# Where VectorE rounds the second layer's FFN weights: a new order and new places for 36 pieces of work

## The chip, the cores and the metric

One Trainium2 chip; the program runs on all 8 cores. Each core computes its own 4 of the 32 sequences (256 token rows, held as two tiles of 128) with the same weights, and nothing passes between cores. The time is device microseconds of the slowest core. TensorE (PE) multiplies, VectorE (DVE), ScalarE (ACT) and GpSimd (POOL) do the rest, SyncE (SP) issues nearly all transfers. Each engine takes its instructions in the written order and waits on semaphores.

## The reference, cut to what matters

Two decoder layers on x of shape (32, 64, 256). Layer 0: quantized self-attention, cross-attention, and a mixture of 64 experts with a shared one. Layer 1: causal attention, a latent cross-attention, and an FFN whose weights are rounded to fp8 before use:

```python
wq = w.astype(jnp.float8_e4m3fn).astype(x.dtype)      # _quantized_matmul: y = (x @ wq) * scale
gate = jax.nn.silu(_quantized_matmul(x, gate_w, gate_scale))
up   = _quantized_matmul(x, up_w, up_scale)
return _quantized_matmul(gate * up, down_w, down_scale)   # gate, up: 256 x 768; down: 768 x 256
```

## The kernel before, in words

**The expert loop.** The 66 experts (64, the shared one, one empty) are 33 pairs (PAIRS). For each pair p, PE computes gate and up (`expert_in`, L603, 12 matmuls), spreads the routing weights (`routing_in`, L613; L617 for the last pair), and multiplies back (`expert_out`, L629, 6 matmuls). In PE's order `expert_in(p+2)` and `routing_in(p+2)` stand ahead of `expert_out(p)`. ACT takes silu of the gate (L1004), makes the high fp16 half of pair p+5's weights (`split_hi`, a copy recorded at L796), and the high half of the hidden values (L796 too); POOL makes the low half of the hidden values (L1180). DVE multiplies by up (L1517) and by the routing weight (L1522), then makes the low half of the weights of pair p+5 (`split_lo`, L1235), which exists for p below 28 (AHEAD = 5). Behind pairs 9, 12, 19 and 22 (LATENT_AT) ACT also copies four small blocks into `kvd`. The sum of all pairs is added to x by DVE (L1529), from which the second layer starts.

**The rounding.** The three FFN matrices arrive as six chunks of 128x768 fp32 (FCHUNKS = 6): 0 and 1 hold gate, 2 and 3 up, 4 and 5 down. SP issues their loads among those of the expert weights, into slots of `wreg` that early pairs have left. DVE rounds each with six pieces, each one instruction over 128x768: `exponent` (L1491, bitwise and, fp32 in SBUF by a scalar), `step` (L1495, maximum and multiply by scalars), `add` (L1497) and `subtract` (L1499, two SBUF tensors each), `test` (L1501, fp16 by a scalar) and `guard` (L1503, two fp16 tensors). The pieces of one chunk wait for each other. `exponent` also waits for the chunk's load and for a slot to be free (`s2_done`, counted by `expert_out`). `ROUNDING` is the fixed order of the 36 pieces, and `round_to(n)` does all up to the n-th. In the kernel before, the order is exponent and step of all six chunks, then the other four pieces chunk by chunk. One piece stands at the end of each of pairs 19 to 30; the other 24 stand in the second layer, by `ROUND`: behind the norm that feeds the causal attention (`xT`), behind the copy of each tile's values (`v`, L1540), behind the causal score maxima (`probs`, L1224 and L1226), behind the division of its output (`y`, L1548 and L1551), behind the norm that feeds the latent attention (`q_xT`), behind the last sums of the latent softmax (`probs1`, L1567 and L1569), and between the two tiles of the last addition (`add`, within `moments`; L1585 adds a tile's output to x, L1208 takes its statistics).

**What the second layer waits for.** DVE's L1540 waits for PE's projection (L665), L1558 for the causal output (L506), the latent score maxima L1224 for PE's scores (L716), L1585 for the latent output (L745). Between them PE transposes (L353) and runs filler matmuls on zeros (L366, L369; `keep_warm`). POOL scales the latent probabilities (L1193, two of them close behind one another for the last tile). At the FFN, PE waits until all six chunks are ready (`f_ready`), then runs `ffn_in` (L772) and `ffn_out` (L780).

Of the kernel before, what the change touches and what calls it, by code (L numbers as in the profile page):

```python
# [23 lines left out]
DC = D // P  # L24
# [11 lines left out]
PAIRS = NE // 2  # L36
WCOLS = 2 * DC * P + D
# [3 lines left out]
FFN = 768  # L41
FC = FFN // P
AHEAD = 5
FCHUNKS = (2 * DC * FFN + FC * D) // WCOLS
FFN_SLOT, STEP_SLOT = 5, 5 + FCHUNKS
FFN_PAIR = 18

ROUNDING = [(what, c) for c in range(FCHUNKS) for what in ("exponent", "step")]
ROUNDING += [(what, c) for c in range(FCHUNKS) for what in ("add", "subtract", "test", "guard")]
ROUND = dict(xT=16, v=(20, 20), probs=23, y=26, q_xT=28, probs1=32, add=36)  # L50

STEPS = dict(qkv="g0:4 g1:5 t0 g2:4 t1 g3:5 t2 g4:4 t3", qk0="g5:5 t4", qk1="g6:4", s0="t5 g7:5", s1="t6 a0:4 t7 a1:5", p00="a2:4",
             p01="", p10="", y0="", p11="", y1="a3:5 a4:4 a5:5", yT="", out="a6:4 a7:5 n0:4 n1:5 n2:4 n3:5", xn="n4:4 n5:5", xout="n6:4 n7:5")
# [65 lines left out]
def b3(ap, n):  # L119
    return ap.unsqueeze(2).broadcast_to([ap.shape[0], ap.shape[1], n])  # L120
# [6 lines left out]
def g16(ap, n):  # L127
    return ap.rearrange("p (h d) -> p h d", d=n)
# [7 lines left out]
def count(layer, u, h):  # L136

    return 2 * (TILES * layer + u) + h + 1
# [8 lines left out]
def build(nc, x_in, ctx_in, consts, maskb, picks, l0w, router, experts, wproj, wout, wqrT, wkrT, wkcqT, wq,  # L147
          wkckv, woT, ffn_w, ffn_scale, down_scale, out):
    with ExitStack() as ctx:
# [6 lines left out]
        S = Signals(*(ctx.enter_context(nc.semaphore(name)) for name in SIGNALS))  # L156
# [95 lines left out]
        rstds = sb("rstds", [P, TILES])  # L252
        nhalf = sb("nhalf", [P, TILES])
        st = per_tile("st", sum(n for _, n in STATS))

        def stat(u):
            ends = [sum(n for _, n in STATS[:k + 1]) for k in range(len(STATS))]
            return Stats(*(st[u][:, end - n:end] for end, (_, n) in zip(ends, STATS)))
# [91 lines left out]
        def _(pe):  # L350
# [424 lines left out]
            def ffn_out(m):  # L775
                s = m % 3
                for k, h in enumerate((b_hi, b_lo)):
                    pe.wait_ge((S.f_h_hi, S.f_h_lo)[k], m + 1)
                    for u in TILE:
                        last = pe.matmul(acc[u], h[s][:, u * P:u * P + P], fw_d[:, m], start=(m == 0 and k == 0), stop=(m == FC - 1 and k == 1), skip_group_check=True)  # L780
                last.then_inc(S.f_s2, 1)

            keep_warm(WARM1["ffn"], 5)
            pe.wait_ge(S.b_done, TILES)
            pe.wait_ge(S.f_ready, FCHUNKS)
            for m in range(3):
                ffn_in(m)
            for m in range(FC):
                if m + 3 < FC:
                    ffn_in(m + 3)  # L790
                ffn_out(m)
# [405 lines left out]
        def _(dve):  # L1197
# [20 lines left out]
            def normalize(u):  # L1218
                return dve.tensor_scalar(xn[u], x[:, u], moment[:, u, 0:1], rstds[:, u:u + 1], ALU.subtract, ALU.mult)

            def less_max(o, u, h, scores, n, sub_done, ps=None):
                ps = psW[u] if ps is None else ps
                dve.wait_ge(scores, n)
                o.step((u, h), dve.tensor_reduce(half(T[u].rmax, h), g16(half(ps, h), SEQ), AX.X, ALU.max))  # L1224
                o.mine((u, h))
                dve.tensor_tensor(g16(half(E[u], h), SEQ), g16(half(ps, h), SEQ), b3(half(T[u].rmax, h), SEQ), ALU.subtract).then_inc(sub_done, 1)  # L1226

            def normed_lo(u, n, xT):
                dve.wait_ge(S.m_hi, n)
                dve.tensor_tensor(xT_lo[:, :, u * P:u * P + P], xT, xT_hi[:, :, u * P:u * P + P], ALU.subtract).then_inc(S.m_lo, 1)  # L1230

            def split_lo(p):
                dve.wait_ge(S.w_hi, p + 1)
                w = slot(p)
                dve.scalar_tensor_tensor(w16[:, w + WCOLS:w + 2 * WCOLS], stage[:, p % STAGES], WSCALE, w16[:, w:w + WCOLS],  # L1235
                                          ALU.mult, ALU.subtract).then_inc(S.w_lo, 1)
# [249 lines left out]
            def round_piece(what, c):  # L1486
                raw, step, test, w = ffn_raw[c], ffn_step[c], ffn_test[c], ffn_f16[c]
                if what == "exponent":
                    dve.wait_ge(ffn_loaded[c], 16)
                    dve.wait_ge(S.s2_done, STEP_SLOT + c + 1)  # L1490
                    r.step(("f", c), dve.tensor_scalar(step.bitcast(I32), raw.bitcast(I32), 0x7F800000, None, ALU.bitwise_and))  # L1491
                    return
                r.mine(("f", c))
                if what == "step":
                    r.step(("f", c), dve.tensor_scalar(step, step, F8MIN, F8STEP, ALU.max, ALU.mult))  # L1495
                if what == "add":
                    r.step(("f", c), dve.tensor_tensor(raw, raw, step, ALU.add))  # L1497
                if what == "subtract":
                    r.step(("f", c), dve.tensor_tensor(w, raw, step, ALU.subtract))  # L1499
                if what == "test":  # L1500
                    r.step(("f", c), dve.tensor_scalar(test, w, F8OVER, 0.0, ALU.mult, ALU.mult))  # L1501
                if what == "guard":
                    dve.tensor_tensor(w, w, test, ALU.add).then_inc(S.f_ready, 1)  # L1503
# [3 lines left out]
            def round_to(n):  # L1507
                while rounded[0] < n:
                    round_piece(*ROUNDING[rounded[0]])
                    rounded[0] += 1  # L1510

            for p in range(PAIRS):
                s = p % 2
                dve.wait_ge(S.sg, p + 1)
                if p >= 2:
                    dve.wait_ge(S.h32, p - 1)
                r.step(s, dve.scalar_tensor_tensor(b_a[s], ps_gu[p % GU][:, TOK:2 * TOK], 1.0 / WSCALE, b_sg[s], ALU.mult, ALU.mult))  # L1517
                r.mine(s)
                dve.wait_ge(S.prod, p + 1)
                if p >= 2:  # L1520
                    dve.wait_ge(S.h_lo, p - 1)
                dve.tensor_tensor(b_h[s], ps_rw[s], b_a[s], ALU.mult).then_inc(S.h32, 1)  # L1522
                if p + AHEAD < PAIRS:
                    split_lo(p + AHEAD)
                if p > FFN_PAIR:
                    round_to(min(p - FFN_PAIR, 2 * FCHUNKS))
            dve.wait_ge(S.s2_done, PAIRS)
            for u in TILE:
                dve.scalar_tensor_tensor(x[:, u], acc[u], 1.0 / WSCALE, x[:, u], ALU.mult, ALU.add).then_inc(S.b_done, 1)  # L1529
# [4 lines left out]
            for u in TILE:  # L1534
                dve.wait_ge(S.a_rstd, 2)
                normalize(u).then_inc(S.a_xn, 1)
            round_to(ROUND["xT"])
            for u in TILE:
                dve.wait_ge(S.c_v_ps, u + 1)
                dve.tensor_copy(qkv[u][:, 2 * D:3 * D], psW[u][:, 2 * D:3 * D]).then_inc(S.a_v, 1)  # L1540
                round_to(ROUND["v"][u])
            for u, h in HALVES:
                less_max(o, u, h, S.a_s_ps, count(1, u, h), S.a_sub)
            round_to(ROUND["probs"])
            ps = [g16(ps_y[u][:, 0:HEADS * (HD + 1)], HD + 1) for u in TILE]
# [3 lines left out]
            for u in TILE:  # L1549
                o.mine(u)  # L1550
                dve.tensor_tensor(g16(qkv[u][:, 0:D], HD), ps[u][:, :, 0:HD], b3(T[u].rl, HD), ALU.mult).then_inc(S.a_yn, 1)  # L1551
            round_to(ROUND["y"])

# [7 lines left out]
            for u in TILE:  # L1561
                dve.wait_ge(S.x_rstd, 2)
                normalize(u).then_inc(S.x_xn, 1)
            round_to(ROUND["q_xT"])
            def latent_probs(u, h):
                dve.wait_ge(S.l_exp, count(0, u, h))
                o.step((u, h), dve.tensor_reduce(half(T[u].l, h), g16(half(E[u], h), SEQ), AX.X, ALU.add))  # L1567
                o.mine((u, h))
                dve.reciprocal(half(T[u].rl, h), half(T[u].l, h)).then_inc(S.l_sum, 1)  # L1569
# [9 lines left out]
            for h in range(2):  # L1579
                latent_probs(1, h)  # L1580
            round_to(ROUND["probs1"])

# [7 lines left out]
                normalize(u).then_inc(S.m_xn, 1)  # L1590
            for u in TILE:
                normed_lo(u, TILES + u + 1, psW[u][:, 0:D].rearrange("p (c q) -> p c q", c=DC))
            def ffn_hidden(m):
                s = m % 3
                dve.wait_ge(S.f_sg, m + 1)
                if m >= 3:
                    dve.wait_ge(S.f_h_lo, m - 2)
                dve.scalar_tensor_tensor(b_h[s], PS[:, 4 + s, TOK:2 * TOK], fsc[:, FC + m:FC + m + 1], b_sg[s], ALU.mult, ALU.mult).then_inc(S.f_h32, 1)

            ffn_hidden(0)  # L1600
            for m in range(FC):
                s = m % 3
                if m + 1 < FC:
                    ffn_hidden(m + 1)
                dve.wait_ge(S.f_h_hi, m + 1)
                dve.tensor_tensor(b_lo[s], b_h[s], b_hi[s], ALU.subtract).then_inc(S.f_h_lo, 1)
# [81 lines left out]
```

## Time and profile before

| what | value |
|---|---|
| median of 3 runs | 227.51 us (227.44 to 227.72) |
| the profiled execution | 228.33 us |
| its span on the slowest core (core 2) | 226.4 us; the other cores 223.7 to 224.8 |
| expert loop, first L1517 to the L1529 behind it | 85.89 to 156.52 us |
| second layer, to the end of the span | 156.52 to 226.4 us |
| granted TensorE clock, all cores | 0.999 to 1.000 |
| busy: PE, DVE, ACT, POOL | 89%, 76%, 54%, 27% |

In rows that give busy time by stretch, the columns are: the stretch, its length, the busy us (and instructions) of PE, PE's weight loads (PEld), DVE, ACT and POOL, the granted clock, the busy share of the DMA engines, and GB/s. In rows of groups, "idle before" is the time for which the engine stood still just ahead of them; in rows in order of time the same stands in brackets, with what ended it.

The 1.9 us between the execution's time and its span lie outside the instructions. All times inside the span are of core 2; its stages are those of the others, 1.6 to 2.8 us later.

### The profile page before, as it was taken

How to read it: one execution, taken by the hardware profiler on the slowest of the kernel's cores; microseconds unless marked ns; L12 is line 12 of the kernel's file. 1: busy time of each engine (PE TensorE's matmuls, PEld its weight loads, DVE VectorE, ACT ScalarE, POOL GpSimd, SP SyncE). 2: the span in 40 equal slices, each digit the busy share in tenths (PEclk: the TensorE clock that was granted, in tenths of full speed). 3: DMA queues.
4: the chain of work that ended last, by engine and by line, in shares of the span. 5: the costliest groups of instructions: out<-in, count | busy, mean ns of one | idle time of the engine just before them, and what ended most of it. 6: DMA issues, size and time to landing. Idle time of an engine off the chain costs nothing.

```text
span 226.4 us, 4864 instructions; the slowest of 8 cores (223.7 to 226.4 us)
## 1 busy us (share of the span) xinstructions
PE 202.5 (89%) x1837; PEld 151.2 (67%) x1837; DVE 172.2 (76%) x388; ACT 121.4 (54%) x285; POOL 60.5 (27%) x89
## 2 busy tenths in 40 slices
PE   0179999999899897999999998898899999999993
PEld 0135778885357384888888886685456668888481
DVE  2598739888849689968898999985769943896464
ACT  2555386345494267898887775434275213364171
POOL 4106069001051303433444333332130010340100
PEclk9999999999999999999999999999999999999999
DMA  6999899941003505999999830000000000000001
GB/s 129 200 204 171 250 270 312 363 131 60 0 0 103 224 4 140 283 346 267 291 315 291 257 116 3 1 3 0 0 0 3 0 4 0 0 3 0 0 0 49
DMA packets 14392, 27.15 MB, mean 120 GB/s; under 512 B 2528, under 2 KB 7456, under 8 KB 13856
## 3 DMA queue, kind: packets, MB, share of 16 engines
q1 hardware_dynamic: 14080, 25.78, 40.0%
q10 hardware_dynamic: 288, 1.05, 1.4%
q8 instruction: 15, 0.25, 0.4%
q14 instruction: 9, 0.07, 0.1%
HBM read 26.56 MB, written 0.26 MB: 118 GB/s over the span
## 4 chain that ended last, share of the span: by engine, by line
PE 53%; DVE 24%; issue 8%; ACT 5%; DMA 4%; POOL 3%; SPq 1%; POOLq 0%; DVEq 0%; ACTq 0%
PE PS L603 11%; PE PS L629 6%; PE PS L353 5%; PE PS L366 5%; DMA wreg<-l0w_dram 4%; DVE wreg L1235 4%; PE PS L708 3%; PE PS L396 3%; PE PS L772 2%; PE PS L403 2%; PE PS L665 2%; PE PS L479 2%; DVE hid L1517 2%; DVE wreg L1491 2%; PE PS L716 2%
## 5 line engine op out<-in xcount | busy, mean ns | idle before, releaser
L603 PE MATMUL PS<-xT_hi,wreg 128*128 128x256 f16 x264 | 48.3, 273 | 0.0
L1180 POOL TENSOR_TENSOR hid<-hid 128x256 f16<-128x256 f32 x33 | 27.9, 846 | 50.1 <-ACT hid L796 50.1
L603 PE MATMUL PS<-xT_lo,wreg 128*128 128x256 f16 x132 | 36.0, 273 | 0.0
L366 PE MATMUL PS<-zeros 128*128 128x512 bf16 x113 | 33.8, 392 | 0.0
L1235 DVE SCALAR_TENSOR_TENSOR wreg<-stage,wreg 128x768 f16<-128x768 f32 x33 | 31.2, 950 | 0.0
L629 PE MATMUL PS<-wreg,hid 128*128 128x256 f16 x198 | 28.4, 273 | 2.9 <-POOL hid L1180 2.0
L603 PEld LDWEIGHTS PS<-xT_hi,wreg 128*128 128x128 f16 x264 | 25.8, 98 | 3.2 <-issue 0.2
L796 ACT ACTIVATE wreg<-stage 128x768 f16<-128x768 f32 x33 | 27.3, 835 | 0.1
L796 ACT ACTIVATE hid<-hid 128x256 f16<-128x256 f32 x37 | 15.4, 416 | 18.4 <-DVE hid L1522 17.2
L629 PEld LDWEIGHTS PS<-wreg,hid 128*128 128x128 f16 x198 | 17.9, 98 | 8.5 <-POOL hid L1180 4.7
L1224 DVE TENSOR_REDUCE st<-PS 128x8 f32<-128x512 f32 x16 | 11.0, 685 | 12.6 <-PE PS L469 6.4
L1517 DVE SCALAR_TENSOR_TENSOR hid<-PS,hid 128x256 f32<-128x256 f32 x33 | 13.8, 419 | 7.0 <-ACT hid L1004 6.8
L366 PEld LDWEIGHTS PS<-zeros 128*128 128x128 bf16 x113 | 11.2, 104 | 10.4 <-issue 4.2
L353 PE MATMUL PS<-cst,E 128*128 128x128 f32 x68 | 10.6, 286 | 8.3 <-ACT E L796 7.5
L1127 POOL TENSOR_TENSOR rstds<-rstds,nhalf 128x2 f32<-128x2 f32 x6 | 4.2, 696 | 48.5 <-DVE rstds L1216 48.5
L796 ACT ACTIVATE opT<-PS 128x256 f32<-128x256 f32 (+1 forms) x16 | 6.6, 436 | 16.2 <-PE PS L353 16.2
L353 PEld LDWEIGHTS PS<-cst,E 128*128 128x128 f32 x68 | 8.0, 145 | 10.9 <-DMA cst<-consts_dram 7.5
L1522 DVE TENSOR_TENSOR hid<-PS,hid 128x256 f32<-128x256 f32 x33 | 14.0, 424 | 1.1
L603 PEld LDWEIGHTS PS<-xT_lo,wreg 128*128 128x128 f16 x132 | 12.9, 98 | 1.5
L1004 ACT ACTIVATE hid<-PS 128x256 f32<-128x256 f32 x33 | 12.3, 374 | 1.9 <-PE PS L603 1.6
L1226 DVE TENSOR_TENSOR E<-PS,st 128x512 f32<-128x512 f32 x16 | 11.1, 692 | 0.6
L820 ACT ACTIVATE PT<-PS 128x512 f32<-128x512 f32 x12 | 6.8, 599 | 5.4 <-PE PS L353 5.4
(215 smaller groups left out, 393.1 us busy)
## 6 DMA issues: line engine op xcount, KB each, us to landing
stage<-experts_dram SPq DMA_DIRECT2D x33, 384.0 KB, 5.8
wreg<-ffn_w_dram SPq DMA_DIRECT2D x6, 384.0 KB, 6.0
wreg<-wq_dram SPq DMA_DIRECT2D x2, 1024.0 KB, 9.1
wreg<-woT_dram SPq DMA_DIRECT2D x2, 1024.0 KB, 15.8
wreg<-l0w_dram SPq DMA_DIRECT2D x4, 256.0 KB, 7.8
wreg<-wkcqT_dram SPq DMA_DIRECT2D x8, 128.0 KB, 5.1
kq<-picks_dram ACTq DMA_DIRECT2D x2, 512.0 KB, 7.1
wreg<-wqrT_dram SPq DMA_DIRECT2D x4, 192.0 KB, 6.8
```

The source lines that it names most:

```text
L353: last = pe.transpose(dst[:, k * P:(k + 1) * P], src, ident)
L366: pe.matmul(PS[:, bank, :].rearrange("p (a n) -> p a n", a=2), zeros[:].bitcast(BF16)[:, 0:P], rep(zeros[:].bitcast(BF16), 2), start=True, ...
L603: last = pe.matmul(ps_gu[s][:, TOK * h:TOK * h + TOK], w16[:, w + off:w + off + P], xT[:, c], start=(k == 0), stop=(k == 5))
L629: last = pe.matmul(acc[u], h[s][:, u * P:u * P + P], w16[:, w + off:w + off + D], start=(p == 0 and k == 0), stop=(p == PAIRS - 1 and k == ...
L796: return act.activation(o, i, ACT.Copy, **kw)
L1004: act.activation(b_sg[p % 2], ps_gu[p % GU][:, 0:TOK], ACT.Silu, scale=1.0 / WSCALE).then_inc(S.sg, 1)
L1180: pool.tensor_tensor(b_lo[p % 2], b_h[p % 2], b_hi[p % 2], ALU.subtract).then_inc(S.h_lo, 1)
L1224: o.step((u, h), dve.tensor_reduce(half(T[u].rmax, h), g16(half(ps, h), SEQ), AX.X, ALU.max))
L1226: dve.tensor_tensor(g16(half(E[u], h), SEQ), g16(half(ps, h), SEQ), b3(half(T[u].rmax, h), SEQ), ALU.subtract).then_inc(sub_done, 1)
L1235: dve.scalar_tensor_tensor(w16[:, w + WCOLS:w + 2 * WCOLS], stage[:, p % STAGES], WSCALE, w16[:, w:w + WCOLS], ALU.mult, ALU.subtract).the ...
L1517: r.step(s, dve.scalar_tensor_tensor(b_a[s], ps_gu[p % GU][:, TOK:2 * TOK], 1.0 / WSCALE, b_sg[s], ALU.mult, ALU.mult))
L1522: dve.tensor_tensor(b_h[s], ps_rw[s], b_a[s], ALU.mult).then_inc(S.h32, 1)
```

## The change

The order of the 36 pieces becomes chunk by chunk, all six pieces of a chunk together. In the expert loop no piece stands while `split_lo` still has work; one piece stands behind each of pairs 28 to 32 (all of chunk 0 but its guard). The other 31 stand at the same places of the second layer in other numbers: 5 at `xT`, 4 at the first `v`, 2 at `probs`, 2 at `y`, 7 at `q_xT`, 6 at `probs1`, 5 at `add`. A last call stands behind the low halves of the FFN's inputs, and finds nothing left, as `add` is already 36. PE waits for 4 chunks ahead of `ffn_in` (IN_FIRST = 2·2·768/768) and for all 6 ahead of the first `ffn_out`.

```diff
-ROUNDING = [(what, c) for c in range(FCHUNKS) for what in ("exponent", "step")]
-ROUNDING += [(what, c) for c in range(FCHUNKS) for what in ("add", "subtract", "test", "guard")]
-ROUND = dict(xT=16, v=(20, 20), probs=23, y=26, q_xT=28, probs1=32, add=36)
+ROUNDING = [(what, c) for c in range(FCHUNKS) for what in ("exponent", "step", "add", "subtract", "test", "guard")]
+IN_FIRST = 2 * DC * FFN // WCOLS
+ROUND = dict(xT=10, v=(14, 14), probs=16, y=18, q_xT=25, probs1=31, add=36, down=36)
@@ TensorE, ffn_out(m)
                     pe.wait_ge((S.f_h_hi, S.f_h_lo)[k], m + 1)
+                    if (m, k) == (0, 0):
+                        pe.wait_ge(S.f_ready, FCHUNKS)
@@ TensorE, ahead of ffn_in
-            pe.wait_ge(S.f_ready, FCHUNKS)
+            pe.wait_ge(S.f_ready, IN_FIRST)
@@ VectorE, end of each pair
-                if p > FFN_PAIR:
-                    round_to(min(p - FFN_PAIR, 2 * FCHUNKS))
+                if p >= PAIRS - AHEAD:
+                    round_to(p - (PAIRS - AHEAD) + 1)
@@ VectorE, behind normed_lo of the FFN's inputs
+            round_to(ROUND["down"])
```

## Rows read from the trace of the kernel before

**Rows 1.** The page of the slowest core: its head, and the chain by engine.

```profile
span 226.4 us, 4864 instructions; the slowest of 8 cores (223.7 to 226.4 us)
...
PE 53%; DVE 24%; issue 8%; ACT 5%; DMA 4%; POOL 3%; SPq 1%; POOLq 0%; DVEq 0%; ACTq 0%
```

**Rows 2.** Busy time by stretch: nine pairs before the rounding starts, nine with it.

```profile
105.28:123.78 18.50, 18.50 (x172) 16.59 (x170) 15.24 (x28) 15.02 (x35) 7.97 (x10) 1.00 0.97 294
123.78:147.41 23.63, 21.96 (x194) 17.85 (x193) 23.29 (x36) 14.77 (x35) 8.09 (x10) 1.00 0.32 100
```

**Rows 3.** The chain that ended last: start us, us, engine, line; expert_in of pairs 5, 19, 32.

```profile
92.98 1.31 PE PS L603 x12
...
122.02 1.32 PE PS L603 x12
...
152.00 1.31 PE PS L603 x12
```

**Rows 4.** VectorE in order of time, expert loop: start us, us, line [idle before, releaser].

```profile
105.99 0.42 DVE L1517 SCALAR_TENSOR_TENSOR hid<-PS,hid 128x256 f32<-128x256 f32 x1 [0.97 <-ACT hid L1004]
...
123.78 0.43 DVE L1517 SCALAR_TENSOR_TENSOR hid<-PS,hid 128x256 f32<-128x256 f32 x1 [0.33 <-ACT hid L1004]
...
125.44 1.03 DVE L1491 TENSOR_SCALAR wreg<-wreg 128x768 int32<-128x768 int32 x1
126.50 0.42 DVE L1517 SCALAR_TENSOR_TENSOR hid<-PS,hid 128x256 f32<-128x256 f32 x1
...
147.41 0.41 DVE L1517 SCALAR_TENSOR_TENSOR hid<-PS,hid 128x256 f32<-128x256 f32 x1
...
148.20 0.55 DVE L1495 TENSOR_SCALAR wreg<-wreg 128x768 f32<-128x768 f32 x1
...
153.96 0.42 DVE L1517 SCALAR_TENSOR_TENSOR hid<-PS,hid 128x256 f32<-128x256 f32 x1 [0.76 <-ACT hid L1004]
...
156.52 0.76 DVE L1529 SCALAR_TENSOR_TENSOR x<-PS,x 128x256 f32<-128x256 f32 x2 [1.68 <-PE PS L629]
```

**Rows 5.** VectorE's groups by line, 156 to 212 us: busy us, mean ns, idle before.

```profile
L1499 DVE TENSOR_TENSOR fw<-wreg 128x768 f16<-128x768 f32 x6 | 6.5, 1078 | 0.2
L1497 DVE TENSOR_TENSOR wreg<-wreg 128x768 f32<-128x768 f32 x6 | 5.8, 960 | 0.0
...
L1503 DVE TENSOR_TENSOR fw<-fw,wreg 128x768 f16<-128x768 f16 x6 | 3.3, 557 | 0.2
...
L1501 DVE TENSOR_SCALAR wreg<-fw 128x768 f16<-128x768 f16 x6 | 2.2, 359 | 0.2
```

**Rows 6.** VectorE in order of time, second layer, at the places of rounding.

```profile
159.89 0.95 DVE L1497 TENSOR_TENSOR wreg<-wreg 128x768 f32<-128x768 f32 x1
...
163.50 0.42 DVE L1540 COPY qkv<-PS 128x256 f32<-128x256 f32 x1 [0.68 <-PE PS L665]
...
166.74 0.42 DVE L1540 COPY qkv<-PS 128x256 f32<-128x256 f32 x1
...
181.11 0.42 DVE L1558 TENSOR_TENSOR x<-x,PS 128x256 f32<-128x256 f32 x1
...
189.58 0.69 DVE L1224 TENSOR_REDUCE st<-PS 128x8 f32<-128x512 f32 x1 [4.69 <-PE PS L716]
...
200.21 1.02 DVE L1497 TENSOR_TENSOR wreg<-wreg 128x768 f32<-128x768 f32 x1
...
204.60 0.42 DVE L1585 TENSOR_TENSOR x<-x,PS 128x256 f32<-128x256 f32 x1 [0.68 <-PE PS L745]
...
209.87 0.42 DVE L1585 TENSOR_TENSOR x<-x,PS 128x256 f32<-128x256 f32 x1 [1.55 <-PE PS L745]
```

**Rows 7.** GpSimd's latent scaling: duration ns min/median/max, first and last start us.

```profile
L1193 POOL TENSOR_TENSOR E<-E,st x4: 1044/1044/1757, 192.7 to 200.4; 128x512 f32<-128x512 f32 x4
```

**Rows 8.** TensorE's weight loads, 199.5 to 203.5 us: busy us, mean ns, idle before.

```profile
L353 PEld LDWEIGHTS PS<-cst,E 128*128 128x128 f32 x8 | 0.9, 140 | 0.2
```

**Rows 9.** TensorE in order of time, the causal output's second tile.

```profile
180.04 1.03 PE L506 MATMUL PS<-wout_s,opT 128*128 128x256 f32 x4
```

## The prediction

> **What bounds the kernel now.** I read the head of the page and the chain by engine first: over the whole span PE holds 53% of the chain and DVE 24% [rows 1]. So DVE, which the change relieves and loads, matters in some stages only, and the next view has to find them. The chain in order of time gives the two paces of the expert loop. From the expert_in of pair 5 (92.98 us) to that of pair 19 (122.02 us) it runs on PE alone, 14 pairs in 29.04 us, 2.074 us a pair; pair 32's comes at 152.00, 13 pairs in 29.98 us, 2.306 a pair [rows 3]. The busy times of two stretches say why. In the nine pairs ahead of the rounding PE is busy for 18.50 of 18.50 us and DVE for 16.59. In the nine with it DVE is busy for 23.29 of 23.63 us and PE for only 21.96, though it has the same matmuls [rows 2]. DVE has become the bound. Its own timeline shows the pace: L1517 of pair 19 at 123.78, of pair 20 at 126.50, of pair 28 at 147.41, so 2.61 us a pair for the last eight; the piece behind the first takes 1.03 us [rows 4]. Behind pair 28 DVE has no splitting, the piece takes 0.55 us, and L1517 waits for ACT again [rows 4]. In the second layer DVE mostly ends its places of rounding ahead of PE: it stands for 0.68, 4.69, 0.68 and 1.55 us there, always until a matmul of PE [rows 6].
>
> **The change, part by part.**
>
> *1. Nine pieces leave pairs 19 to 27.* Between 123.78 and 147.41 DVE needs 23.63 us for nine pairs. Without them it has 23.63 - 9 x 1.03 = 14.4 us of work, which PE's pace, 9 x 2.074 = 18.7 us, covers. So these pairs fall back to PE's pace. What is gained is not the 9.3 us removed but the distance of the paces, 23.63 - 18.7 = 5.0 us on DVE's clock. Part of that is borrowed time: behind pair 28 the old kernel runs at (153.96 - 147.41) / 4 = 1.64 us a pair, catching up, because the in-matmuls run three pairs ahead and PE had stood still. The new one can't, it has no arrears. The honest sum is therefore on PE: expert_in of pair 32 would start at 122.02 + 13 x 2.074 = 148.98 instead of 152.00: **3.0 us earlier**.
>
> *2. The loop's tail.* In the old kernel L1517 of pair 32 comes at 153.96, 1.96 us behind the start of its expert_in; pair 19's comes 1.76 us behind (122.02 to 123.78) [rows 3, 4]. The 0.2 us more is ACT, busy with pair 31's high half since DVE was late with it. With DVE ahead, 1.76 is the figure, **0.2 us** more. From L1517 to L1529 stays 156.52 - 153.96 = 2.56 us. L1529 comes at 148.98 + 1.76 + 2.56 = 153.30 instead of 156.52: 3.2 us.
>
> *3. Five pieces behind pairs 28 to 32* (exponent, step, add, subtract, test of chunk 0). DVE's work per pair without splitting is about 0.9 us for L1517 and L1522, and with the longest piece (0.96, taken from rows 5) 1.9 us, under PE's 2.07. Price nothing; without that cover each would cost at most the 1.0 us that it lasts. The last, test, is 0.36 us [rows 5] and runs while ACT copies pair 32's high half, ahead of POOL.
>
> *4. What else hid behind the slow pairs.* ACT's kvd copies behind pairs 19 and 22 now meet the fast pace. The same copies behind pair 9 delay L1517 of pair 10 by 0.97 us (105.99), and PE's chain runs on unbroken at 2.074 from pair 5 to 19 [rows 3, 4]: price 0. Weight transfers: with PE at its pace they fill 0.97 of the DMA time at 294 GB/s, and yet PE is busy all the time; behind 123.78 the share is 0.32 [rows 2], as nearly all is loaded. SP's last expert loads wait for DVE's splits, so they move earlier with them; its FFN loads, which wait for PE, aren't moved past anything. Price 0, bound 0.3.
>
> *5. 31 pieces in the second layer instead of 24.* Prices: exponent and step 0.55 each when nothing delays them [rows 4], add and subtract 0.96 (one subtract was longer, hence the mean of 1.08), test 0.36, guard 0.56 [rows 5]; the four pieces from 159.89 end 0.68 before 163.50, so at 162.82, 2.93 us for a sum of 2.84: 0.03 between pieces. A whole chunk is 4.08 us. The seven more pieces net are ten exponents and steps (5.8) less chunk 0's add, subtract and test (2.4): 3.4 us more of DVE. I go from place to place in the old times [rows 6]; all of them shift by the 3.2 us alike.
> - xT, 5 pieces, 3.69 us from 159.89: ends 163.58, where L1540 could start at 163.50. 0.08 late, but the causal scores that need this first copy start in PE's order only behind the second tile's projection.
> - v, 4 pieces: L1540 0.42 and 2.11 us: ends 166.11, before 166.74.
> - probs and y get 2 pieces each (1.97 and 0.95 us) instead of 3 and 3. Looks like a gain, as the chain leads over DVE there. But L1558's second instruction starts at 181.11, and its matmuls end at 180.04 + 1.03 = 181.07 [rows 9]: PE would hold it. Gain 0.0.
> - q_xT, 7 pieces. DVE is free at 189.58 - 4.69 = 184.89 after two (0.95 us), so it starts at 183.94; seven take 4.66: ends 188.60, 1.0 before L1224.
> - probs1, 6 pieces from 200.21, 4.08 us and a wait: POOL scales the last probabilities beside them, from 200.4 for 1.044 us when undisturbed [rows 7], so DVE is held until 201.45 at most, 1.24 us. Ends between 205.2 and 205.5, so the first L1585 is 0.6 to 0.9 late (204.60). PE has no instruction that needs it.
> - add, 5 pieces: the old kernel needs 209.87 - 1.55 - 204.60 = 3.72 us for L1585, the statistics and four pieces, so 0.79 for the first two; with five pieces 4.29. Ends between 209.5 and 209.8, and the second L1585 waits for PE until 209.87. This is the tightest place: 0.05 to 0.4 us spare. Price 0, bound 0.6 (each piece there 0.1 longer).
>
> *6. PE's waits.* All six chunks are ready at 209.8 at the latest, FFN matmuls need xT, which come behind 209.87. So the split wait (4, then 6) is worth 0, and the call `down` finds nothing to do.
>
> Sum: -3.0 - 0.2 + 0 = **-3.2 us**. Against its own time, the profiled execution goes from 228.33 to 225.1 (span 226.4 to 223.2). It lies 0.8 above the median of the runs; the same 3.2 off 227.51 gives **224.3 us**.
>
> **A rule weighed against the trace.** Scalar pieces take 0.55 us alone and 1.03 in the loop [rows 4]; POOL's scaling takes 1.044 us and once, the last one beside a DVE add at 200.21, 1.757 [rows 6, 7]. So DVE and POOL hold each other up by whole instructions. The Trainium skill, SBUF — State Buffer, section "SBUF: two separate sides", says that they share a pair of ports as an exclusive lock for a whole instruction, taken by DVE's two-port modes and by its operations on two SBUF tensors. By that rule, the trace agrees in both rows. As a mechanism of this kernel: the first piece at probs1 is now a 0.55 us step instead of a 0.95 add, so POOL's last scaling gets through at least 0.4 us earlier, at most 1.757 - 1.044 = 0.71. If PE waited for it, the time would be 223.6 to 223.9. But the eight loads L353 that take POOL's results stand with 0.2 us of idle in all [rows 8]: PE comes from other work and finds them nearly ready. I add nothing, and keep it as a rival.
>
> **The rivals.**
> - *A, the sum above:* 224.3, by itself 223.9 to 224.8.
> - *B, PE waited for POOL's scaling:* 223.7. For it: 1.757 against 1.044. Against: idle 0.2.
> - *C, exponents and steps keep the price of the loop, 1.03:* each costs 0.48 more in the second layer: q_xT has three, 188.60 + 1.44 = 190.04, 0.5 late; probs1 and add have three, 1.0 to 1.4 late. Together 1.5 to 1.9 lost: 225.8 to 226.2. Against: in the last pairs they took 0.55, and POOL has nothing else to do in the second layer but scaling and rsqrt.
> - *D, the kvd copies are not hidden:* 1.0 us of ACT each at pairs 19 and 22, at most 2.0: 225.3 to 226.3. Against: pair 9.
> - *E, the other side: DVE becomes the second layer's bound.* The place is the second layer's chain through L1540, L1224 and L1585, the price all that DVE gets: 3.4 us at 0.55 a piece, 10 x 0.48 = 4.8 more at 1.03, so 8.2. It decides against the change from 3.2 us uncovered: 227.7 with the small price (no change), 232.5 with the large. I put the case at 229. For it: margins of 0.05 and -0.08. Against: the 4.69 us of idle takes seven pieces by itself.
> - *F, the change doesn't speed the loop:* another wait at 2.3 us a pair stands behind DVE, weights for instance. 227.5. Against: pairs 5 to 19 ran at 2.074 with fuller DMA.
>
> **How the numbers follow.** A 0.80, B 0.05, C 0.05, D 0.05, E 0.03 (0.02 slower, 0.01 no change), F 0.02. Differences within 0.2%, 0.45 us, can't be told from no change here. Faster: A to D, 0.95. Same: F and part of E, 0.03. Slower: 0.02. The range goes from B's 223.7 to C's and D's lower ends, 225.3: it leaves out E, F and most of C and D, and holds the bounds of parts 4 and 5 (0.3 and 0.6).
>
> **What would show it.** Right: the chain on PE with expert_in every 2.07 us through pair 32; DVE busy for some 80% of pairs 19 to 27 and waiting 0.3 us for ACT at each L1517; from L1529 to the end of the span 69.9 us as before; idle before the L1224 after q_xT about 1 us instead of 4.69; idle before the second L1585 under 0.4 us; f_ready no releaser of PE. Wrong: PE gaps at pairs 20 to 24 (D), exponents of 1.03 us behind 153 us (C), L1585 with no idle and a longer second layer (C, E), L745 ending earlier against L1529 (B).

## The result

The changed kernel takes 224.24 us (median of 4 runs, 223.84 to 225.01) against 227.62 us (4 runs, 227.44 to 227.74) for the kernel before: ratio 0.9856, 95% interval 0.9826 to 0.9887, 3.3 us faster by the ratio and 3.4 by the medians. Medians and ratios, here and below, leave out the few executions in which some cores were granted a lower clock (0.83 to 0.98) and took longer. A second set, taken on one chip beside a variant, gives 0.984 (0.9813 to 0.9867). The profiled execution takes 223.95 us, with a span of 222.1 us on its slowest core, now core 7. It is 4.4 us shorter than the profiled one of before; a part of that is not the change's. The first L1519 (L1517 before; the lines behind line 779 moved by two or three) comes at 84.88 us on core 7 and came at 85.89 on core 2, and this start differs by some 2 us between cores of one execution, in both kernels. So from here on I measure inside the span, from the first L1519 to the L1531 behind the expert loop, from there to the second L1587 (L1585 before), and from there to the start of DVE's last two additions (L1615, before L1612). These intervals agree within 0.03 us on all eight cores of each kernel: 70.62, 53.35 and 13.52 us before, 67.42, 53.25 and 13.52 after. **The gain is 3.2 us in the expert loop and 0.10 us in the second layer.**

The page's head and chain by engine of the changed kernel, and then its chain in order of time (start us, us, engine, line): the expert_in of pairs 5, 19 and 32, and the loop's end. It answers to [rows 1, 3].

```profile
span 222.1 us, 4865 instructions; the slowest of 8 cores (220.2 to 222.1 us)
...
PE 65%; DVE 15%; issue 6%; ACT 4%; DMA 4%; POOL 3%; SPq 1%; POOLq 0%; DVEq 0%; ACTq 0%
```

```profile
91.97 1.31 PE PS L603 x12
...
121.01 1.31 PE PS L603 x12
...
147.97 1.32 PE PS L603 x12
149.32 0.39 ACT hid L1006
149.74 0.44 DVE hid L1519
150.20 0.44 DVE hid L1524
150.66 0.42 ACT hid L798
151.15 0.68 POOL hid L1182
151.87 0.41 PE PS L629 x2
152.30 0.76 DVE x L1531 x2
```

From pair 5 to 19 PE takes 29.04 us, as before, and from 19 to 32 now 26.96 us, 2.074 us a pair in both; no other engine is on the chain between them. DVE's share of the chain fell from 24% to 15%. Nine pairs at the old places of the rounding, with the columns of [rows 2]:

```profile
121.70:140.30 18.60, 18.60 (x173) 16.67 (x172) 15.26 (x28) 15.29 (x36) 7.87 (x9) 1.00 0.50 152
```

PE is busy for all of it, DVE for 82%, where it was busy for 99%. The second layer on VectorE, in order of time, at the places of [rows 6]:

```profile
155.67 0.55 DVE L1505 TENSOR_TENSOR fw<-fw,wreg 128x768 f16<-128x768 f16 x1
...
159.28 0.42 DVE L1542 COPY qkv<-PS 128x256 f32<-128x256 f32 x1
...
162.52 0.42 DVE L1542 COPY qkv<-PS 128x256 f32<-128x256 f32 x1 [0.89 <-PE PS L665]
...
176.89 0.42 DVE L1560 TENSOR_TENSOR x<-x,PS 128x256 f32<-128x256 f32 x1 [0.31 <-PE PS L506]
...
185.35 0.69 DVE L1226 TENSOR_REDUCE st<-PS 128x8 f32<-128x512 f32 x1 [1.04 <-PE PS L716]
...
195.98 0.62 DVE L1497 TENSOR_SCALAR wreg<-wreg 128x768 f32<-128x768 f32 x1
196.63 1.68 DVE L1499 TENSOR_TENSOR wreg<-wreg 128x768 f32<-128x768 f32 x1
...
200.68 0.41 DVE L1587 TENSOR_TENSOR x<-x,PS 128x256 f32<-128x256 f32 x1
...
205.55 0.42 DVE L1587 TENSOR_TENSOR x<-x,PS 128x256 f32<-128x256 f32 x1 [0.57 <-PE PS L745]
```

All but one of these places still end in DVE waiting for PE, or in time: the first L1542 starts 6.98 us behind L1531, as before. The first L1587 is the exception, and late by 0.3 us: 48.38 us behind L1531 (200.68 - 152.30), before 48.08 (204.60 - 156.52). The wait ahead of L1226 has shrunk from 4.69 to 1.04 us, that ahead of the second L1587 from 1.55 to 0.57.

### The profile page after: what moved, and what is told of

It is laid out like the page before. It is cut to its first block, busy times and chain, and to the rows that moved or that the text cites. A ratio compares the mean times of both kernels' runs of the same rounds, so it can differ in the third digit from the quotient of the medians.

```text
span 222.1 us, 4865 instructions; the slowest of 8 cores (220.2 to 222.1 us)
## 1 busy us (share of the span) xinstructions
PE 201.6 (91%) x1837; PEld 152.4 (69%) x1837; DVE 169.0 (76%) x388; ACT 122.4 (55%) x285; POOL 60.1 (27%) x89
## 4 chain that ended last, share of the span: by engine, by line
PE 65%; DVE 15%; issue 6%; ACT 4%; DMA 4%; POOL 3%; SPq 1%; POOLq 0%; DVEq 0%; ACTq 0%
PE PS L603 18%; PE PS L629 9%; PE PS L366 5%; PE PS L353 5%; DMA wreg<-l0w_dram 4%; PE PS L708 3%; PE PS L396 3%; PE PS L772 3%; PE PS L403 2%; PE PS L665 2%; PE PS L479 2%; PE PS L389 2%; PE PS L716 2%; PE PS L469 2%; PE PS L506 2%
## 5 line engine op out<-in xcount | busy, mean ns | idle before, releaser
L629 PE MATMUL PS<-wreg,hid 128*128 128x256 f16 x198 | 27.2, 273 | 0.9 <-ACT hid L798 0.5
L1519 DVE SCALAR_TENSOR_TENSOR hid<-PS,hid 128x256 f32<-128x256 f32 x33 | 13.9, 422 | 10.4 <-ACT hid L1006 10.3
L629 PEld LDWEIGHTS PS<-wreg,hid 128*128 128x128 f16 x198 | 19.0, 98 | 4.1 <-POOL hid L1182 1.0
L353 PE MATMUL PS<-cst,E 128*128 128x128 f32 x68 | 10.5, 286 | 8.7 <-ACT E L798 7.8
L1226 DVE TENSOR_REDUCE st<-PS 128x8 f32<-128x512 f32 x16 | 11.0, 686 | 8.7 <-PE PS L469 6.1
L353 PEld LDWEIGHTS PS<-cst,E 128*128 128x128 f32 x68 | 8.1, 145 | 11.2 <-DMA cst<-consts_dram 7.8
```

The costliest lines, as they stand in the source:

```text
L353: last = pe.transpose(dst[:, k * P:(k + 1) * P], src, ident)
L629: last = pe.matmul(acc[u], h[s][:, u * P:u * P + P], w16[:, w + off:w + off + D], start=(p == 0 and k == 0), stop=(p == PAIRS - 1 and k == ...
```

## The experiments

Each is the changed kernel with one edit, but for e1, which is the kernel before with one. "Loop" is the first L1519 to L1531, "layer" from there to the second L1587, "FFN" from there to the start of DVE's last two additions. Intervals are those of most cores; line numbers differ by up to three between kernels.

| run | ratio to before (95%) | median us | loop | layer | FFN |
|---|---|---|---|---|---|
| before | 1 | 227.62 | 70.62 | 53.35 | 13.52 |
| after | 0.9856 (0.9826-0.9887) | 224.24 | 67.42 | 53.25 | 13.52 |
| after again | 0.9840 (0.9813-0.9867) | 224.47 | 67.42 | 53.26 | 13.52 |
| e1 order only | 1.0031 (1.0011-1.0051) | 228.9 | 71.63 | 53.25 | 13.51 |
| e2 places only | 0.9852 (0.9821-0.9883) | 224.66 | 67.42 | 53.34 | 13.52 |
| e3 every other pair | 0.9882 (0.9843-0.9921) | 225.34 | 68.46 | 53.25 | 13.52 |
| e10 the same, kvd early | 0.9895 (0.9855-0.9935) | 225.5 | 67.85 | 53.26 | 13.52 |
| e4 ten at the addition | 1.0038 (1.0014-1.0063) | 228.79 | 67.42 | 55.66 | 13.51, or 14.82 to 15.17 |
| e11 the same, filled | 0.9954 (0.9932-0.9976) | 227.12 | 67.42 | 55.66 | 13.51 |
| e5 kvd early | one run | 224.25 | 67.42 | 53.25 | - |
| e6 wait for all chunks | one run | 224.99 | 67.42 | 53.25 | 13.52 |
| e7 add first | one run | 224.81 | 67.42 | 53.34 | - |
| e9 last low half on DVE | 0.9837 (0.9812-0.9862) | 224.42 | 67.13 | 53.25 | - |

The medians of before in the three later sets were 227.96 to 228.13, so ratios, not medians, are to be compared between rows.

**Is it the order or the places?**

```diff
 e1, in the kernel before:
-ROUNDING = [... ("exponent", "step")]; ROUNDING += [... ("add", "subtract", "test", "guard")]
+ROUNDING = [(what, c) for c in range(FCHUNKS) for what in ("exponent", "step", "add", "subtract", "test", "guard")]
 e2, in the changed kernel: the reverse of this
```

> The kernel before with the new order of pieces alone: 12 pieces stay behind pairs 19 to 30, 24 in the second layer. Behind pairs 19 to 27 now stand two exponents, two steps, two adds, a subtract, a test and a guard. Theory (DVE and POOL exclude each other for a whole instruction also where DVE reads two SBUF tensors): an add or a subtract there waits for POOL's low half as an exponent does and takes about 1.4 us instead of 0.95; the pairs' pace rises by 1.0 us in all, and with an add or subtract less light in the tail the time is 228.3 to 229.0. Rival (only the exponent's and step's kind is held up): an add takes 0.95 in the loop as anywhere, and the time is 227.3 to 227.8, that of before. If the order were part of the gain, it would be below 227.

> The changed kernel with the old order of pieces (all exponents and steps first): only the places and their numbers are new. Theory: the whole gain is pairs 19 to 27 at TensorE's pace, so 224.2 to 224.6, first L1519 to L1531 67.4 us, L1531 to the second L1587 53.2 to 53.4. Rival (the order matters, for locks or for the margins at the latent addition): 0.5 to 1.5 us slower, with a second L1587 that does not wait.

e1 is slower than before: the loop is 1.01 us longer, where 1.0 was expected. Its pieces in the loop, in the trace of e1 (its lines are one lower than before's) on VectorE in order of time (start us, us, line):

```profile
128.17 1.03 DVE L1494 TENSOR_SCALAR wreg<-wreg 128x768 f32<-128x768 f32 x1
130.78 1.43 DVE L1496 TENSOR_TENSOR wreg<-wreg 128x768 f32<-128x768 f32 x1
133.78 1.43 DVE L1498 TENSOR_TENSOR fw<-wreg 128x768 f16<-128x768 f32 x1
136.78 0.83 DVE L1500 TENSOR_SCALAR wreg<-fw 128x768 f16<-128x768 f16 x1
139.18 1.03 DVE L1502 TENSOR_TENSOR fw<-fw,wreg 128x768 f16<-128x768 f16 x1
...
149.13 0.95 DVE L1498 TENSOR_TENSOR fw<-wreg 128x768 f16<-128x768 f32 x1
```

Every kind of piece takes about 0.48 us more in a pair that splits than alone: 1.03 for 0.55, 1.43 for 0.95, 0.83 for 0.36, 1.03 for 0.56. Each of them starts 0.25 to 0.33 us behind the start of POOL's low half, which lasts 0.87. Behind pair 28, where DVE has nothing between L1522 and the piece, POOL has not begun, and a subtract takes its 0.95. So an add or a subtract in the loop costs 0.4 us more than an exponent, and the same places with the new order are worse. The rival, that two-tensor pieces are not held up, is out. e2 has all of the loop's gain without the new order. **The gain of the loop is the places; the order by itself adds nothing to it, and in the old places costs 1.0 us.** The 0.1 us of the second layer is another matter: e1 has it (53.25) and e2 hasn't (53.34), see e7 below.

**How does lateness of DVE become lost time of TensorE?**

```diff
 e3:
-                if p >= PAIRS - AHEAD:
-                    round_to(p - (PAIRS - AHEAD) + 1)
+                if p in (19, 21, 23, 25, 27):
+                    round_to((p - 17) // 2)
 e10, on top of e3; e5, alone:
-LATENT_AT = (9, 12, 19, 22)
+LATENT_AT = (9, 12, 15, 18)
```

> The changed kernel with its five loop pieces behind pairs 19, 21, 23, 25 and 27 instead of 28 to 32. Theory (what costs is the distance of the two paces beyond a lead: DVE's pair without a piece takes 1.66 us against PE's 2.07, the pieces add 0.94, 0.94, 1.35, 1.35 and 0.75, together 20.2 us against 18.7 in nine pairs, and PE only stalls once DVE is about 1.95 us late): no matmul waits, 224.2 to 224.6, though DVE ends pair 27 some 1.5 us late. Rival (each piece in a pair that splits costs its share of the 3.2 us gained): five ninths of 3.2, 1.8 us, so 226.0.

Neither came true: 68.46 us, a loss of 1.04 where my theory had 0 and the rival 1.8. VectorE in order of time (pairs 19, 23 and 26), and then POOL and TensorE at pair 26, in e3 (core 1). POOL's low half is what PE waits for:

```profile
123.74 0.42 DVE L1519 SCALAR_TENSOR_TENSOR hid<-PS,hid 128x256 f32<-128x256 f32 x1 [0.33 <-ACT hid L1006]
...
133.38 0.42 DVE L1519 SCALAR_TENSOR_TENSOR hid<-PS,hid 128x256 f32<-128x256 f32 x1 [0.83 <-ACT hid L1006]
...
141.05 0.41 DVE L1519 SCALAR_TENSOR_TENSOR hid<-PS,hid 128x256 f32<-128x256 f32 x1
```

```profile
142.45 0.87 POOL L1182 TENSOR_TENSOR hid<-hid 128x256 f16<-128x256 f32 x1 [2.14 <-ACT hid L798]
...
143.38 0.39 PE L629 MATMUL PS<-wreg,hid 128*128 128x256 f16 x2 [0.34 <-POOL hid L1182]
```

The wait of 0.83 us at pair 23 is what I had left out. ACT's kvd copies stand behind pair 22's high half, which came late since DVE was; so they delay the next silu, and DVE, already the late one, waits for it. At pair 26 (141.05) DVE is 17.31 us behind pair 19, and seven pairs of PE's pace are 14.52: it is 2.79 us late. The lead was too large as well: I had assumed 1.95 us, with which 2.79 would have cost 0.84, and it cost 1.04. e10 takes the copies out of the way:

> The kernel of e3 (five pieces behind pairs 19, 21, 23, 25, 27) with ACT's kvd copies behind pairs 9, 12, 15 and 18. In e3 ACT's copies behind pairs 19 and 22 stood on the path, since ACT was already late there, and DVE waited 0.83 us for ACT at pair 23. Theory (that wait pushed DVE beyond the lead of 1.7 to 1.9 us that TensorE has): pair 28 is 20.2 to 20.6 us behind pair 19 instead of 21.4, TensorE does not stall, first L1519 to L1531 is 67.4 to 67.6 us, time 224.2 to 224.7. Rival (pieces in splitting pairs cost by themselves): 68.4 us as in e3.

e10 missed its forecast too: TensorE still stalls. VectorE at pairs 19 and 26, and TensorE, in e10 (core 2):

```profile
123.95 0.42 DVE L1519 SCALAR_TENSOR_TENSOR hid<-PS,hid 128x256 f32<-128x256 f32 x1 [0.82 <-ACT hid L1006]
...
140.16 0.41 DVE L1519 SCALAR_TENSOR_TENSOR hid<-PS,hid 128x256 f32<-128x256 f32 x1
```

```profile
142.48 0.39 PE L629 MATMUL PS<-wreg,hid 128*128 128x256 f16 x2 [0.27 <-POOL hid L1182]
```

Pair 28 comes 20.27 us behind pair 19, as the sum of the pieces says, but the loop is 67.85 us, 0.43 above the best. Again the copies: moved to pair 18, they make pair 19 itself 0.49 us late (38.38 us behind the first L1519 instead of 37.89), so the row of pieces starts with a debt. At pair 26 DVE is 0.49 + 16.21 - 14.52 = 2.18 us late (140.16 less 123.95 is 16.21). The largest lateness, what TensorE lost (its expert_in of pair 32 behind that of pair 19, less 26.96 us), and what the loop lost against 67.42:

| run | DVE's largest lateness | TensorE lost | lateness less that | loop lost |
|---|---|---|---|---|
| before | 23.63 - 18.67 = 4.96 (pair 28) | 3.02 | 1.94 | 3.20 |
| e1 | 24.63 - 18.67 = 5.96 (pair 28) | 4.21 | 1.75 | 4.21 |
| e3 | 17.31 - 14.52 = 2.79 (pair 26) | 1.06 | 1.73 | 1.04 |
| e10 | 2.18 (pair 26) | 0.44 | 1.74 | 0.43 |

(18.67 us is what the same nine pairs take in the changed kernel.) **PE loses the largest lateness less a lead of 1.74 us, or 1.94 where POOL isn't held up.** The lead can be read in the changed kernel, where nothing stalls, at the same pair 26:

```profile
138.70 0.87 POOL L1182 TENSOR_TENSOR hid<-hid 128x256 f16<-128x256 f32 x1 [1.21 <-ACT hid L798]
...
140.93 0.82 PE L629 MATMUL PS<-wreg,hid 128*128 128x256 f16 x6
```

POOL's low half is ready at 139.57. The matmuls that read it are the last two of the six, which start 0.11 us apart, so the first of these starts at 141.37, 1.80 us later. When PE has to wait, in e3, it starts 0.06 us behind POOL's end (143.32 to 143.38). So DVE can be 1.80 - 0.06 = 1.74 us late before PE stands still. In the kernel before, no piece runs beside POOL at pair 28, and POOL takes 0.67 us instead of 0.87:

```profile
148.81 0.67 POOL L1180 TENSOR_TENSOR hid<-hid 128x256 f16<-128x256 f32 x1 [1.73 <-ACT hid L796]
```

That is the 0.20 us more of lead there; in e1 a subtract runs beside POOL at pair 28, POOL takes 0.86, and the lead is 1.75. The loop of before still lost 3.20 and not 3.02, since its last pairs run on DVE and ACT, which are 0.2 us behind PE at pair 32: the tail of part 2 of the prediction. The loss is counted once for a row of pairs, not per pair. The rival, a cost of each piece by itself, is out, as five pieces cost 1.04 and 0.43 us and nine 3.2.

> The changed kernel with ACT's kvd copies behind pairs 9, 12, 15 and 18 instead of 9, 12, 19 and 22. Theory (they are hidden at PE's pace): first L1519 to L1531 stays 67.4 us, no idle of PE in either. Rival (they cost part of their 1.0 us each near the end of the loop): the interval shrinks by up to 2 us.

e5's loop is 67.42: as long as DVE is on time, the kvd copies behind pairs 19 and 22 are hidden. In the changed kernel they delay L1519 of pairs 20 and 23 by 0.65 and 0.50 us, within the lead.

**What is the margin at the latent addition worth?**

```diff
 e4:
-ROUND = dict(xT=10, v=(14, 14), probs=16, y=18, q_xT=25, probs1=31, add=36, down=36)
+ROUND = dict(xT=10, v=(14, 14), probs=16, y=18, q_xT=25, probs1=26, add=36, down=36)
 e11, on top of e4, in WARM1:
-m_xT=20
+m_xT=46
```

> The changed kernel with five pieces moved from behind the last latent sums to between the two tiles of the latent addition: ten stand there. Theory (the place had 0.57 us to spare, and DVE then sets the second L1587): 3.5 us more there, less the spare and less the first L1587's 0.4 us earlier start: 2.5 us slower, 226.7. Rival (the place isn't on the path, or PE's own work behind it covers more): 224.3 to 225.

The second L1587 comes 2.41 us later, as the theory had it, but the kernel is slower than before, 4.1 us behind the changed one by the ratios (1.0038 less 0.9856). My price of 2.5 us was too low. The rest is in the FFN, where DVE's part is 1.3 to 1.7 us longer on six cores. TensorE's first instruction behind the wait, and stretches with the columns of [rows 2], of e4 on core 1 (its first FFN matmul starts at 212.70):

```profile
211.38 0.76 PE L353 MATMUL PS<-cst,xn 128*128 128x128 f32 x4 [2.92 <-DVE xn L1221]
```

```profile
211.00:213.00 2.00, 1.60 (x9) 0.79 (x9) 1.37 (x4) 0.70 (x2) 0.00 (x0) 1.00 0.00 0
213.00:215.00 2.00, 2.00 (x11) 1.41 (x11) 0.02 (x1) 0.47 (x1) 0.00 (x0) 0.55 0.00 0
215.00:217.00 2.00, 2.00 (x13) 1.47 (x12) 0.76 (x2) 0.78 (x2) 0.00 (x0) 0.60 0.00 0
217.00:219.00 2.00, 2.00 (x20) 1.80 (x19) 1.61 (x5) 1.55 (x4) 0.00 (x0) 1.00 0.00 0
```

The fillers had been sized for the old wait. With DVE late, PE stood for 2.92 us, and behind it the granted clock was 0.55 and 0.60 in two stretches of 2 us at the start of the FFN, that is mostly the lower of its two levels, 1.2 GHz; from L1587 to the end DVE took 15.17 us instead of 13.52. Six of the eight cores show this (14.82 to 15.17), while cores 2 and 5 have the same idle of 2.92 and 2.93 us and kept the full clock (13.51). The slowest core sets the time, and all seven executions took 228.0 to 229.8 us: none shows a time without this cost. e11 fills the gap:

> The kernel of e4 (ten pieces at the latent addition) with 46 instead of 20 units of filler matmuls on TensorE behind the latent output, so that it doesn't stand for 2.9 us ahead of the FFN. Theory (of e4's loss, 2.4 us is DVE's late add and 1.7 us is the FFN at half clock behind the idle time): the granted clock of the FFN is 1.00, the second L1587 to the end takes 16.5 us instead of 18.3, the second layer up to it stays 55.65, and the time falls by 1.7 us to about 227. Rival (the longer FFN comes from something else in the new order): no change.

TensorE's fillers in order of time, and two stretches, of e11 on core 6:

```profile
205.70 5.13 PE L366 MATMUL PS<-zeros 128*128 128x512 bf16 x23
```

```profile
213.00:215.00 2.00, 2.00 (x21) 1.80 (x19) 0.58 (x2) 1.08 (x3) 0.00 (x0) 1.00 0.00 0
215.00:217.00 2.00, 2.00 (x21) 1.80 (x19) 1.89 (x5) 1.73 (x5) 0.00 (x0) 1.00 0.00 0
```

The FFN is back at 13.50 to 13.52 us on all cores, with the clock at 1.00 on the core shown, the layer stays 55.66, and the ratio falls from 1.0038 to 0.9954, 1.9 us. So of e4's loss 2.4 us are DVE's late addition, and 1.3 to 1.7 us by the intervals are the low clock behind the idle time; the ratios, known to 0.5 us each, agree with that. The rival, something else in the new order, is out: e11 keeps the order and fills the gap alone.

**Where do the 0.10 us of the second layer come from?**

```diff
 e7:
-... q_xT=25, ...
+... q_xT=26, ...
```

> The changed kernel with 26 pieces up to q_xT instead of 25, so that the place behind the last latent sums begins with an add, as in the kernel before, and not with a step. Theory (the 0.1 us that the second layer gained comes from POOL's last scaling, which a step of 0.55 us holds up less than an add of 0.95): POOL's last scaling takes 1.76 us again instead of 1.35, and L1531 to the second L1587 is 53.35 us again instead of 53.25. Rival: 53.25 stays, with the 0.1 us from elsewhere.

POOL's scaling of the latent probabilities: duration in ns, min/median/max, first of the changed kernel, then of e7 (core 0):

```profile
L1195 POOL TENSOR_TENSOR E<-E,st x4: 1042/1042/1352, 188.5 to 196.1; 128x512 f32<-128x512 f32 x4
```

```profile
L1195 POOL TENSOR_TENSOR E<-E,st x4: 1042/1042/1752, 189.1 to 196.8; 128x512 f32<-128x512 f32 x4
```

With an add as the first piece beside it POOL's last scaling takes 1.75 us, as before [rows 7], and the layer 53.34; with a step 1.35 and 53.25. e2, which has a subtract there, also has 53.34; e1, with a test of 0.36 us there, has POOL at 1.15 and 53.25. So PE waits for a small part of those 0.4 us only: the eight loads L353 that take POOL's results last 1.11 us in the kernel before and 1.01 in the changed one. A gain of 0.1 us is below what the timed runs can show; the traces show it on all eight cores.

**PE's waits.**

```diff
 e6:
-            pe.wait_ge(S.f_ready, IN_FIRST)
+            pe.wait_ge(S.f_ready, FCHUNKS)
```

> The changed kernel with TensorE waiting for all six chunks ahead of ffn_in, as in the kernel before. Theory (all chunks are ready before the FFN's inputs are): no difference, 67.42 and 53.25 us, and the second L1587 to the end 16.5 us. Rival (the split wait is worth something): up to 0.5 us longer from the second L1587 to the end.

67.42, 53.25 and 13.52 us: no difference in any interval.

**A step further.** Behind the loop stands a chain ACT 0.42, POOL 0.68, PE 0.41 [after's chain above].

```diff
 e9: POOL makes the low halves of pairs 0 to 31; behind the loop on VectorE:
+            dve.wait_ge(S.h_hi, PAIRS)
+            dve.tensor_tensor(b_lo[last], b_h[last], b_hi[last], ALU.subtract).then_inc(S.h_last, 1)
```

> The changed kernel with the low half of the last pair's hidden values made by DVE instead of POOL. Theory (the loop's end is a chain of ACT, POOL and PE, and DVE is idle then): 0.42 us instead of 0.68, 0.2 to 0.3 us less from the last L1519 to the addition behind it (2.56 us), 0.2 us less in all, about what can be told. Rival (DVE's start behind ACT costs what it saves): no difference.

> The changed kernel again, beside the next one on the same chip: 224.0 to 224.6, ratio 0.984 to 0.988.

From the last L1519 to the addition behind it (L1531, L1534 in e9) it is 2.28 us instead of 2.56, 0.28 less. Timed beside the changed kernel in the same set the ratios are 0.9837 and 0.984, with intervals of 0.005: that it beats the changed kernel is seen in the traces, not in the time.

## Why the prediction was right, and where a step was off

The forecast was 224.3 us, the measured time 224.24.

1. *PE's pace through pair 32, 3.0 us.* Held: 26.96 us for 13 pairs. The distance of the paces (5.0) was the wrong sum and PE's clock the right one. e1, e3 and e10 give the reason in a form I did not have: PE loses 4.96 less a lead of 1.94, which is 3.02.
2. *The tail, 0.2 us.* Held: the loop is 3.21 us shorter for a forecast of 3.22, and takes 2.56 us from the last L1519 on, as before.
3. *Five pieces in the last pairs, nothing.* Held; each L1519 there waits for ACT by 0.32 or 0.72 us.
4. *The kvd copies, nothing.* Held at PE's pace (e5). In e3 the same copies were not hidden, because DVE was already late. I had named only the favourable case, pair 9, and read it too high: of the 0.97 us that L1517 of pair 10 waits, 0.33 is its usual wait for ACT. The sign that DVE waits 0.3 us at each L1519 missed: it waits 0.97 at pair 20, 0.83 at pair 23 and nothing at pair 21.
5. *The second layer, nothing.* Missed by 0.10 us. I wrote "I add nothing" for POOL's scaling, though rival B had the mechanism; the idle of 0.2 us ahead of PE's loads [rows 8] held 0.1 of real waiting (e7). The places came out as worked: the wait before L1226 is 1.04 for a forecast of 1.0. At probs1 I was 0.3 to 0.6 us too high (0.6 to 0.9 late, measured 0.3). POOL held the pieces up by 0.80 us (0.62 for a step of 0.55, 1.68 for an add of 0.95) and not by up to 1.24, and the exponent and the L1587 behind it each started 0.08 us before the one ahead had ended, where I had added 0.03. So the last place had 0.57 us spare and not 0.05 to 0.4, and the sign of an idle under 0.4 us there missed.
6. *PE's waits, nothing.* Held (e6).

On the rule about the shared ports, first the rows: alone an add takes 0.95 and a test 0.36 us, beside POOL 1.43 and 0.83, where the add reads two tensors and the test one; and POOL's own operation grows from 1.04 to 1.15 beside a test, to 1.35 beside a step and to 1.75 beside an add, that is by the piece's own duration less some 0.24. The Trainium skill, SBUF — State Buffer, section "SBUF: two separate sides", has it as an exclusive lock for a whole instruction, which VectorE operations with two inputs in SBUF take as well against a GpSimd operation that reads SBUF. By that rule the trace agrees with all of these numbers; by a rule that spared two-tensor operations, e1 would have been as fast as before.

Of the rivals, B happened with 0.10 of its 0.4 to 0.7 us. C did not: exponents and steps behind the loop took 0.54 to 0.62. Its argument left out that POOL also makes the keys in the second layer (L1133), but no piece of the changed kernel stands beside them. D and F are out by e5 and by the chain. E is real as a mechanism but didn't happen: e4 makes it happen, with a price that I had put at 2.5 us before the run and that is about 4.1.

What stays open: why two cores of e4 kept the full clock after the same idle time was not tried, and e10 was not run with the copies where they delay neither pair 19 nor 22. Without the debt of 0.49 us the largest lateness would be about 1.69 (an estimate from e10's rows), just below the lead of 1.74, so the loop should be at 67.42 with five pieces in it; no run shows it.

## What to carry to other kernels

When one engine falls behind another that runs ahead of it, the loss here was the largest lateness less the lead, once, and the lead could be read beforehand: how long a result lies ready before the other engine takes it; so work that doesn't fit into a loop is either put where the bounding engine's pace has room, or kept so short that the lead absorbs it. Read the price of a piece at the place where it will stand: in the loop, beside POOL, every VectorE piece here cost 0.48 us more than alone. And when an engine is made late ahead of a stage of matmuls, look at how long TensorE stands: here a gap of 2.92 us brought a lower clock that cost another 1.3 to 1.7 us on six of eight cores.

## What the runs showed of the hardware that was not expected

- An idle time of TensorE of 2.92 us was followed by a low granted clock on six cores of eight (0.50 to 0.56 in the lowest stretch of 2 us on each), and by 1.00 on the other two; an idle time of 0.53 us at the same place, in both kernels, by 1.00 on all.
- An fp16 piece of 0.36 us takes 0.83 beside POOL: the addition is the same 0.48 us for a short and a long piece. In e1 a piece that alone takes 0.36, 0.55 or 0.95 us ends 0.22, 0.42 or 0.81 us behind POOL's operation, so what it waits for is the rest of that operation.
- Intervals inside the span repeat to 0.03 us from core to core and between kernels that differ elsewhere, but for four cores of all the profiles, on which the pairs up to 19 took 0.06 to 0.26 us longer. The start of the expert loop differs by 2 us or more. Differences of 0.1 us can be read there that no timing resolves.
